# Gate inputs as four wide matmuls, x in longer rows, softplus for the logarithm, and batch 0's sums first

## What was changed

x is loaded in four pieces, with four consecutive tokens (2 KB) in a partition's row instead of rows of 512 B, and the copy out of the transposes puts the tokens back in order. The constants come in two transfers, the identity first. The gate weights, padded to 32 columns, are now the stationary operand: four matmuls write the gates of two batches each to a quarter of the partitions of one bank, and one copy and four transposes turn them. Softplus replaces abs, relu, exp and ln, and leaves out a VectorE operation; the sums then carry the other sign, which the split undoes. The sums of batch 0, of batches 1 to 3 and of batches 4 to 7 are handled as three groups instead of two, and batch 0's `toT` is written in parts. The order of `begin` and of `batch` changes on the engines.

```diff
@@ sync
-            sp.dma_start(cst[:], a["cst"]).then_inc(cst_in, 16)
-            for k in range(2):
-                sp.dma_start(xg(k), x_dram[k * B // 2:(k + 1) * B // 2].rearrange("b p c d -> p (b c) d")).then_inc(x0_in[k], 16)
+            sp.dma_start(cst[:, 0:P], a["cst"][:, 0:P]).then_inc(cst_in, 16)
+            for k in range(B // 2):
+                sp.dma_start(xg(k), a["x"][2 * k:2 * k + 2].rearrange("b (p q) d -> (b p) q d", q=2 * C)).then_inc(x0_in[k], 16)
...
@@ tensor
             def gate_inputs(k):
+                pe.wait_ge(wg_sb, 2)
                 pe.wait_ge(x0T_sb, k + 1)
-                for c in range(2 * C * k, 2 * C * (k + 1)):
-                    ins = nc.tensor.matmul(bank[7][:, c * H:(c + 1) * H], xTa[:, c // C, c % C * P:(c % C + 1) * P],
-                                           wvg[:, H * DV:], start=True, stop=True)
...
+                nc.tensor.matmul(bank[7][32 * k:32 * (k + 1), :], wgp[:], xTa[:, 2 * k:2 * k + 2, :].rearrange("p b t -> p (b t)"),
+                                 start=True, stop=True).then_inc(zc_ps, 1)
+            def turn_gates():
+                pe.wait_ge(zT_sb, 1)
+                for c in range(2 * C):
+                    ins = nc.tensor.transpose(bank[7][:, c * P:(c + 1) * P], zT[:, c * P:(c + 1) * P], ident)
+                ins.then_inc(z_ps, 1)
...
             def begin():
                 for k in range(B // 2):
                     x_transposes(k)
-                value1(0)
-                pe.wait_ge(c_in, 32)
                 for k in range(B // 2):
                     gate_inputs(k)
+                turn_gates()
                 head_products()
                 running_sums()
+                value1(0)
                 keys(0, 0)
+                sums_by_row(0)
+                sums_by_row(1)
                 keys(0, 1)
-                sums_by_row(0, 0)
-                sums_by_row(1, 6)
                 keys(0, 2)
+                decay(0, 0)
                 keys(0, 3)
-                pe.wait_ge(g_sb, 4)
-                across_partitions(sw[:, 0:1], 4, wmax, wmax_ps)
+                decay(0, 1)
                 weights(0)
-                decay(0, 0)
+                sums_by_row(2)
...
             def batch(b):
+                keys(b, 0)
                 if b == 1:
                     pe.wait_ge(wmax_all, 1)
                 value1(b)
+                inside(b - 1)
                 across(b - 1)
-                keys(b, 0)
-                inside(b - 1)
+                decay(b, 0)
                 keys(b, 1)
-                decay(b, 0)
                 keys(b, 2)
+                keys(b, 3)
                 decay(b, 1)
-                keys(b, 3)
                 out_proj(b - 1)
@@ scalar
+            def softplus_table():
+                act.wait_ge(half_sb, 1)
+                nc.scalar.activation(lz[:, 2, 0, 0:2], half[:], ACT.Softplus)
             def log_gates():
                 act.wait_ge(z_sb, 1)
-                nc.scalar.activation(lz[:, 1], lz[:, 0], ACT.Abs, scale=1.0 / GATE_NORM).then_inc(act_one, 1)
-                nc.scalar.activation(lz[:, 3], lz[:, 0], ACT.Relu, scale=-1.0 / GATE_NORM)
-                act.wait_ge(act_one, 1)
-                nc.scalar.activation(lz[:, 2], lz[:, 1], ACT.Exp, scale=-1.0).then_inc(act_one, 1)
-                act.wait_ge(act_one, 2)
-                nc.scalar.activation(lz[:, 1], lz[:, 2], ACT.Ln, bias=1.0).then_inc(gate, 1)
+                nc.scalar.activation(lz[:, 1], lz[:, 0], ACT.Softplus, scale=-1.0 / GATE_NORM).then_inc(la_sb, 1)
+            def exp_table():
+                nc.scalar.activation(lz[:, 3, 0, 0:2], half[:], ACT.Exp)
...
             def batch(b):
                 take_value1(b)
                 take_keys(b, 0)
                 take_keys(b, 1)
+                take_keys(b, 2)
+                take_keys(b, 3)
                 decay(b, 0)
-                take_keys(b, 2)
+                take_weights1(b)
                 decay(b, 1)
-                take_keys(b, 3)
                 decay(b, 2)
-                take_weights1(b)
@@ vector
             def begin():
+                gate_weights()
                 constants()
+                sums_frame()
                 log_gates()
                 weight_maximum()
-                dve.wait_ge(lpT_sb, 1)
+                masks_to()
                 first_sums_to(0)
                 sums_from(0)
                 first_sums_to(1)
+                first_sums_to(2)
+                sums_from(1)
                 sums_second()
+                decayed(0, 0)
+                sums_from(2)
                 weight_scale()
-                decayed(0, 0)
-                sums_from(1)
```

More of the change, by code:

```diff
@@ L93, in fused_layers @@
         wqT = sb("wqT", [P, H, P]); wkT = sb("wkT", [P, H, P])
-        wvg = sb("wvg", [P, H * DV + H]); wog = sb("wog", [P, H * DV]); wo = sb("wo", [P, G2, D])
+        wvg = sb("wvg", [P, H * DV + H]); wgp = sb("wgp", [P, 32]); wog = sb("wog", [P, H * DV]); wo = sb("wo", [P, G2, D])
         rows = sb("rows", [P, H + 3 * D])
@@ L116, in fused_layers @@
         xa = sb("xa", [P, B * C, D])
-        la = sb("la", [P, B * C, H])
         lz = sb("lz", [P, 4, B * C, H])
-        cum = sb("cum", [P, 2, B * C, H])
+        cum = sb("cum", [P, 2, B * C, H]); zT = sb("zT", [P, 2 * S])
         lp = sb("lp", [P, B * C, P], BF16)
@@ L167, in fused_layers @@
         wqk_in = sem("wqk_in"); w_in = sem("w_in"); w2_in = sem("w2_in"); c_in = sem("c_in"); cst_in = sem("cst_in")
-        x0_in = [sem("x0_in_first"), sem("x0_in_second")]; x0T_ps = sem("x0T_ps"); x0T_sb = sem("x0T_sb"); z_ps = sem("z_ps"); z_sb = sem("z_sb")
-        am_ps = sem("am_ps"); am_sb = sem("am_sb"); gate = sem("gate"); la_sb = sem("la_sb"); ident_sb = sem("ident_sb")
+        x0_in = [sem(f"x0_in_{k}") for k in range(B // 2)]; wvg_in = sem("wvg_in"); cst2_in = sem("cst2_in"); wg_sb = sem("wg_sb")
+        zc_ps = sem("zc_ps"); zT_sb = sem("zT_sb"); to0_sb = sem("to0_sb"); x0T_ps = sem("x0T_ps"); x0T_sb = sem("x0T_sb"); z_ps = sem("z_ps"); z_sb = sem("z_sb")
+        am_ps = sem("am_ps"); am_sb = sem("am_sb"); la_sb = sem("la_sb"); ident_sb = sem("ident_sb")
         half_sb = sem("half_sb"); from_sb = sem("from_sb")
@@ L197, in xg @@
         def xg(k):
-            return gT[:, 0].rearrange("p h t -> p (h t)")[:, k * B * C * D // 2:(k + 1) * B * C * D // 2].rearrange("p (n d) -> p n d", d=D)
+            return gT[:, 0].rearrange("p h t -> p (h t)")[:, k * 2 * C * D:(k + 1) * 2 * C * D].rearrange("p (n d) -> p n d", d=D)
         block = ctx.enter_context(nc.Block())
@@ L217, in _ @@
         def _(sp):
-            sp.dma_start(cst[:], a["cst"]).then_inc(cst_in, 16)
-            for k in range(2):
-                sp.dma_start(xg(k), x_dram[k * B // 2:(k + 1) * B // 2].rearrange("b p c d -> p (b c) d")).then_inc(x0_in[k], 16)
+            sp.dma_start(cst[:, 0:P], a["cst"][:, 0:P]).then_inc(cst_in, 16)
+            for k in range(B // 2):
+                sp.dma_start(xg(k), a["x"][2 * k:2 * k + 2].rearrange("b (p q) d -> (b p) q d", q=2 * C)).then_inc(x0_in[k], 16)
                 if k == 0:
-                    sp.dma_start(wvg[:], a["wvg"]).then_inc(c_in, 16)
+                    sp.dma_start(wvg[:], a["wvg"]).then_inc(wvg_in, 16)
+                elif k == 1:
+                    sp.dma_start(cst[:, P:], a["cst"][:, P:]).then_inc(cst2_in, 16)
             sp.dma_start(rows[:], a["rows"]).then_inc(c_in, 16)
@@ L257, in x_transposes @@
             def x_transposes(k):
-                pe.wait_ge(x0_in[k // (B // 4)], 16)
+                pe.wait_ge(x0_in[k], 16)
                 for c in range(2 * C):
                     ins = nc.tensor.transpose(bank[k][:, c * P:(c + 1) * P],
-                                              xg(k // (B // 4))[:, k % (B // 4) * 2 * C + c, :], ident)
+                                              xg(k)[:, c, :], ident)
                 ins.then_inc(x0T_ps, 1)
             def gate_inputs(k):
+                pe.wait_ge(wg_sb, 2)
                 pe.wait_ge(x0T_sb, k + 1)
-                for c in range(2 * C * k, 2 * C * (k + 1)):
-                    ins = nc.tensor.matmul(bank[7][:, c * H:(c + 1) * H], xTa[:, c // C, c % C * P:(c % C + 1) * P],
-                                           wvg[:, H * DV:], start=True, stop=True)
-                if k == B // 2 - 1:
-                    ins.then_inc(z_ps, 1)
+                nc.tensor.matmul(bank[7][32 * k:32 * (k + 1), :], wgp[:], xTa[:, 2 * k:2 * k + 2, :].rearrange("p b t -> p (b t)"),
[5 more added lines that the diff above has]
+                ins.then_inc(z_ps, 1)
             def head_products():
@@ L280, in running_sums @@
                 pe.wait_ge(la_sb, 1)
-                nc.tensor.matmul(bank[7][:, 0:B * C * H], upto, la[:].rearrange("p n h -> p (n h)"), start=True, stop=True)\
+                pe.wait_ge(cst2_in, 16)
+                nc.tensor.matmul(bank[7][:, 0:B * C * H], upto, lz[:, 1].rearrange("p n h -> p (n h)"), start=True, stop=True)\
```

(127 more changed lines are left out.)

1 line of the change is left out of this document (removed).

## The computation

```python
alpha = jax.nn.sigmoid((x @ Wg + bg) / 16.0)          # (B, S, H)
def step(state, inp):
    qt, kt, vt, at = inp
    state = at[..., None, None] * state + kt[..., None] * vt[:, :, None, :]
    return (state, jnp.einsum('bhk,bhkv->bhv', qt, state))
```

## Baseline

| what | value |
|---|---|
| time, median of 3 runs | 302.42 us (301.75 to 305.25) |
| the profiled execution: its own time / its span | 302.14 us / 300.3 us |
| TensorE matmuls busy in the span | 271.1 us (90%) |
| VectorE / ScalarE / GpSimd busy | 218.7 / 176.3 / 110.8 us |
| TensorE busy from 0 to 12 us / from 12 to 18 us | 5.74 / 6.00 us |
| mean granted clock of TensorE | 0.993 of full speed |

### Profiler output for the unedited kernel

The page is one execution under the profiler, slowest core; times in us unless marked ns, Lnnn a source line. Parts: engine busy times, 40 slices in busy tenths (PEclk is TensorE's granted clock), DMA queues, the critical chain, the costliest instruction groups (busy, mean ns, idle before and its releaser), DMA issues.

```text
span 300.3 us, 6813 instructions
## 1 busy us (share of the span) xinstructions
PE 271.1 (90%) x2491; PEld 179.3 (60%) x2493; DVE 218.7 (73%) x673; ACT 176.3 (59%) x334; POOL 110.8 (37%) x185
## 2 busy tenths in 40 slices
PE   2997999999999999786687999999999999999893
PEld 2895476675766757343243555757576666757672
DVE  5106977365573755656989799999999999857985
ACT  2336644554555545201379987978978787974340
POOL 4000607346172551212112124553545554440543
PEclk9999999999999999999979999999999999999999
DMA  8910000000000000000000000000000000000001
GB/s 208 369 34 2 0 10 11 21 2 17 2 21 17 2 17 3 2 0 0 0 3 0 2 3 0 2 20 1 21 0 20 2 7 15 1 20 1 0 20 35
DMA packets 8416, 6.84 MB, mean 23 GB/s; under 512 B 784, under 2 KB 7696, under 8 KB 8384
## 3 DMA queue, kind: packets, MB, share of 16 engines
q1 hardware_dynamic: 8384, 6.42, 7.0%
HBM read 5.37 MB, written 1.05 MB: 21 GB/s over the span
## 4 chain that ended last, share of the span: by engine, by line
PE 70%; DVE 16%; ACT 5%; issue 4%; POOL 2%; DMA 2%; SPq 0%; POOLq 0%; DVEq 0%; ACTq 0%
PE bank L349 9%; PE bank L506 9%; PE bank L444 8%; PE bank L531 6%; PE pair L382 4%; PE bank L318 3%; PE pair L429 3%; ACT ee L842 2%; PE bank L405 2%; PE bank L336 2%; PE pair L386 2%; PE bank L304 2%; PE bank L267 2%; PE bank L472 2%; DMA gT<-x_dram 2%
## 5 line engine op out<-in xcount | busy, mean ns | idle before, releaser
L842 ACT ACTIVATE ee<-pair 128x1024 f32<-128x1024 f32 x64 | 63.4, 1026 | 2.3 <-PE pair L429 2.2
L349 PE MATMUL bank<-xT,amat 128*128 128x256 f32 x128 | 34.4, 392 | 1.2 <-ACT amat L783 0.8
L444 PE MATMUL bank<-ee,va 128*32 128x256 f32 x512 | 34.8, 390 | 0.0
L506 PE MATMUL bank<-x3T,wup 128*128 128x256 f32 x128 | 34.6, 400 | 0.0
L809 ACT ACTIVATE gT<-bank 128x512 f32<-128x512 f32 x32 | 19.0, 597 | 15.9 <-PE bank L349 15.9
L349 PEld LDWEIGHTS bank<-xT,amat 128*128 128x128 f32 x128 | 22.9, 189 | 7.6 <-issue 3.2
L506 PEld LDWEIGHTS bank<-x3T,wup 128*128 128x128 f32 x128 | 22.2, 189 | 8.7 <-issue 6.7
L1067 POOL TENSOR_TENSOR toT<-lpT,cst 32x1024 bf16<-32x1024 bf16 x14 | 26.7, 1924 | 0.9
L1356 DVE TENSOR_TENSOR pp<-pair,dd 128x512 f32<-128x512 f32 x24 | 16.3, 680 | 13.7 <-issue 11.4
L1056 POOL TENSOR_SCALAR rstd<-mv 128x2 f32<-128x2 f32 x8 | 1.8, 224 | 54.8 <-DVE mv L1339 54.8
L817 ACT ACTIVATE dd<-pair 128x512 f32<-128x512 f32 x24 | 14.3, 594 | 12.3 <-PE pair L370 12.3
(11 more groups left out here) (228 smaller groups left out, 620.2 us busy)
## 6 DMA issues: line engine op xcount, KB each, us to landing
gT<-x_dram SPq DMA_DIRECT2D x2, 512.0 KB, 4.9
xs<-x_dram SPq DMA_DIRECT2D x8, 128.0 KB, 2.1
out_dram<-yo SPq DMA_DIRECT2D x7, 128.0 KB, 1.8
wup<-wup_dram SPq DMA_DIRECT2D x1, 640.0 KB, 6.4
wqT<-wqT_dram SPq DMA_DIRECT2D x1, 512.0 KB, 6.1
wkT<-wkT_dram SPq DMA_DIRECT2D x1, 512.0 KB, 7.1
wdn<-wdn_dram SPq DMA_DIRECT2D x1, 320.0 KB, 6.9
wqkvo<-wqkvo_dram SPq DMA_DIRECT2D x1, 256.0 KB, 5.6
```

The costliest lines, as they stand in the source:

```text
L349: ins = nc.tensor.matmul(bank[5 - r % 2][:, k * S:(k + 1) * S], amat[:, 2 * r + k, :], xT[:, b % 2, 0:S], start=True, stop=True)
L444: ins = nc.tensor.matmul(bank[4][32 * q:32 * q + 32, (g // 2) * S:(g // 2 + 1) * S], flat[:, first:first + 32], ee[:, g % 2, q, c, :], sta ...
L506: ins = nc.tensor.matmul(bank[bk][:, n * S:(n + 1) * S], wup[:, k, n, :], x3T[:, mm % 2, :], start=True, stop=True)
L842: nc.scalar.activation(ee[:, g % 2, 2 * half_:2 * half_ + 2].rearrange("p q c t -> p (q c t)"), pair[half_][:, :], ACT.Exp, scale=1.0 / (S ...
```

## Timing with the edit

Run time went down by 3.8%.

The changed kernel took 292.25 us (median of 4 runs, 290.64 to 292.49) where the kernel before took 303.3 in the same session (4 runs, 301.75 to 305.25): a ratio of 0.9621, 95% interval 0.955 to 0.9693. Single runs of the kernel before scatter more than those of the others, between 297.93 and 305.34 us over the three sessions of this study (medians 303.3, 300.17 and 301.86). Ratios and intervals compare fast runs alone, those within 1.5% of the fastest of their kernel and session, and of these the medians of the kernel before are 303.3, 299.36 and 300.19. So the gain is 11.0 us in its own session, and 7 to 8 us beside the kernel before of the two later ones.

A forecast was written before the change was run, and what follows sets the result against it. It took the first 38 us as bound by one serial path from x to batch 0's running sums, then TensorE as nearly gapless. 5.2 + 0.8 - 0.6 = 5.4 us; 302.4 - 5.4 = 297.0 us, range 294.8 to 299.8.

The forecast's parts named there:

- the largest term: Front of the kernel, up to the gates: gates end near 13.3 instead of 18.5, a gain of 5.2 us.
- The gates would let the head products start at 13.3 instead of 18.5: Front: transposes done near 8.0, then 3.4 matmuls, 0.6 copy, 1.0 transposes back, 0.3 handovers; 5.2 us gained.
- The head products' 3.63 us would stay: Before batch 0's running sums: the head products stay ahead of them at 3.63 us, with softplus and its table fitting underneath.
- The seven later batches would not change, because their matmuls fill the window: Later batches: reordered, but the same matmuls fill the 12 us window, so nothing gained is expected.
- The steps between the head products and the second batch would give 0.8 and cost 0.6: Batch 0's sums first, smaller `toT` pieces and `fromT` give 0.8 us; across product behind inside products costs about 0.6.
- the 4.41 us of `fromT` left GpSimd's shadow: Later batches' `fromT`: its 4.41 us may leave GpSimd's shadow, counted within the 0.8 us gain.
- The old logarithm was mostly hidden already: Under the head products: the dropped three activations, logarithm and load were mostly hidden there already.
- The load of a function table that the prediction saw dropped: Under the head products: the change drops a load, which was mostly hidden there already.
- The forecast's slower way: Seven batches: first decay exponential behind all four key evictions opens about 1 us TensorE wait each, 304.0 us; slower 0.04.

## Afterwards

### Why the prediction was wrong

The forecast was 297.0 us, by a gain of 5.4 us; 292.25 was measured, below the low end of the range. The direction and the largest term were right, but two terms were left out: the head products became shorter too, and so did the later batches. The main cause of the gain is the gates. With the 16 narrow gate matmuls put back alone into the changed kernel it took 296.59 us, 4.3 more: the gates then took 6.63 us where the wide ones with their copy and turn take 3.73, and the head products 3.40 instead of 1.80. The new order of the batches is the second cause: without it 294.82, 2.6 more. The wide gates put alone into the kernel before gave only 1.6 us, 298.62 beside 300.19, since TensorE then waited for the old logarithm and its clock fell behind that wait.

- **The gates would let the head products start at 13.3 instead of 18.5: right, by terms that made up for each other.** They started at 13.34. The transposes of x ended at 9.6 and not at 8.0, since the second quarter of x arrived only at 6.5 and TensorE still ran them at 1.2 GHz. The four wide matmuls took 2.40 and not 3.4: put alone into the kernel before, with x copied ahead of them, they took 1.07 together, so that matmuls on different quarters of the columns overlap, and in the changed kernel ScalarE's copies of x pace them. The turn back took 0.66 and not 1.0. Nor are the 5.2 us the gates' alone: 0.6 came from the transposes, 2.9 from the gates, and 1.7 from batch 0's value products, which the change moves from ahead of the gates to behind the running sums, and which the sum does not name. (The 32 that the prediction calls matmuls is the count of passes: there were 16 matmuls, and their 6.63 us stands.) The value products stood in the chain of waits of before:

```profile
10.17 1.71 PE bank L304 x4
```

- **The head products' 3.63 us would stay: this step failed.** The sum took that duration over from the trace of before without asking at which clock it was measured, beside a price of 0.86 for a score matmul that comes from a stretch at the full clock. They took 1.80 us at 2.4 GHz, another 1.8 of gain. In the kernel before the clock was low there, but not for lack of work: TensorE ran without a gap from 8.20 to 22.13. The narrow gates did not raise the clock: put back into the changed kernel they ran for 6.63 us without a gap, and it rose only at 18.8, 3.0 us into the head products. Nor did they keep it: with wide matmuls of zeros ahead of them in the kernel before they began at the full clock, and in the profiled execution it fell to a granted 0.50 during them; the head products then took 3.63 again. That execution took 300.53 us, one of the longer half of its runs, and no trace shows the shorter half. With the wide gates the head products ran at the full clock in four of five profiled executions. In the fifth, the changed kernel with the old order of the batches, x came late and they took 3.03. So with wide gates the full clock came in time in most executions and not in all; what sets the moment of its rise stays open. The Trainium skill, in "TensorE: Matmul & The Clock Gate", Part 1, says that the throttled clock is the default and that activity releases it. These traces agree in that TensorE started slowly (eight transposes took 1.97 us in both kernels, against 2.08 for sixteen behind the zeros) and its clock rose behind some microseconds of work; they show besides that a TensorE whose row is full need not raise it or keep it.
- **The seven later batches would not change, because their matmuls fill the window: this step failed too.** A full window says that TensorE had no gap, not that the matmuls take the same time in another order. The period fell from 12.66 to 12.26 us, 2.4 over six periods, and with the old order put back it was 12.66 again. The chain of waits shows where: four passes of keys cost 1.06 us directly behind the products on 32 columns and 0.86 otherwise. The new order puts both groups of such products side by side, so that the array changes its shape fewer times in a batch. In one batch the keys fell from 3.84 to 3.61 us and the products across chunks, now directly behind the other group on 32 columns, from 0.57 to 0.44; one decay product behind them rose from 0.22 to 0.32, and the first scores fell from 0.98 to 0.86 for a reason that is not shown. The Trainium skill, in "TensorEngine Tiling (Array Packing)", Key Properties, says that a change of the tiling mode drains TensorE; the 1.06 against 0.86 agrees with that, but no run here took the drain by itself.
- **The steps between the head products and the second batch would give 0.8 and cost 0.6: too little.** The lead grew there from 7.0 to 8.0 us, by 1.0 instead of 0.2; no run took the two apart. As forecast, the 4.41 us of `fromT` left GpSimd's shadow and took 1.21.
- **The old logarithm was mostly hidden already: true before, no longer after.** It had hidden behind head products of 3.63 us. Behind 1.80 it does not: with the old logarithm put back TensorE waited 1.50 us and the kernel took 293.17, 0.9 more. The load of a function table that the prediction saw dropped was not: both kernels load three.
- **Not foreseen on the other side:** in the changed kernel's profile the clock was low for 6.8 instead of 3.4 us while the next layers fill up, and 0.7 of the lead was lost there. With the old logarithm put back it was 3.4, so this need not come from the change.

The forecast's slower way, a wait in each batch, did not show. By the profiles 5.2 + 1.8 + 1.0 + 2.4 - 0.7 = 9.7, beside spans that differ by 9.9. That accounts for the profiled execution of the kernel before, 302.14 us; beside its shorter runs the gain is 7 to 8, and no trace of those was kept. What stays open: the longer load of x in four pieces, the new place of the value products and the new order of the first batch were not run alone, and why single runs of the kernel before scatter by 7 us was not tracked down. Their mean granted clock differs too, between 0.974 and 0.993, so the course of the clock is not the same in each.

### What to carry to other kernels

Before a duration is carried from a trace into a sum, compare it with the same operation elsewhere in that trace: 16 passes of 128 columns at 0.23 us each, beside others at 0.11 (the head products and the output projection of the kernel before), say that the clock is low, also where the column of the granted clock shows nothing. Many narrow matmuls can cost twice, by themselves (2.9 us here) and by the clock that they leave to the work behind them (1.6 us); a wide product with a cheap turn back (one copy and four transposes, 1.3 us here) is worth trying. And where TensorE has no gaps, the order of its matmuls still has a price: put products of the same tile shape side by side.

### What the hardware showed that was not expected

- Narrow f32 matmuls (128x8 moving, a full 128x128 load each) ran gapless, and in the one execution profiled with zeros ahead of them the granted clock still fell to 0.50 during them. The same 16 matmuls, 32 passes, took 6.63 us at the low clock and 3.98 when they began at the full one.
- Four matmuls with 32 stationary columns and 512 moving ones, each on its own quarter of the columns, took 1.07 us together at the full clock. One of 128 columns and the same width takes 0.86.
- With only the wide gates put into the kernel before, the clock was at full from 11.3 us, before the first of them, and fell at 18.1 us for 3.4 us after TensorE had stood for 1.36 us at 16 us; that cost the keys 1.7 us. With wide gates in the changed kernel and the old order of the batches it rose only at 18.3 us.
- ScalarE's copy of 128x512 f32 out of a bank takes 1.07 us when it writes every fourth element, and 0.60 in order. In the changed kernel these copies pace the gates. The Trainium skill, in "SBUF — State Buffer", Door 1, says that accesses which jump from one 16-byte line to the next pay a penalty; the two durations agree, though no run took another stride.
- The softplus's table is not loaded at the very beginning: the load at 0.72 us is another, and the softplus's own comes at 12.65, behind the copy of the gates. It hides there behind the turn of the gates and the head products. Both kernels load three tables.
